# Moving the candidates' clamp from VectorE to GpSimd in a fused attention and product-key kernel

## The edit

The clamp becomes the last instruction of `candidates` on GpSimd. It waits there for the sums to be written, takes the one input `cand` and a constant, and writes `candc`. VectorE's `clamp_pairs` and its two calls are gone; its `first_pairs` still waits for the same semaphore.

```diff
@@ -358,6 +358,10 @@
                         rl[:, :, 1, b0:b1].unsqueeze(2).broadcast_to([P, H, na, nb]), ALU.add)
                     at += na * nb
                 ins.then_inc(S["cand"], 1)
+                gp.wait_ge(pc, 3)
+                gp.wait_ge(S["cand"], tl + 1)
+                G.tensor_scalar(candc[:, :, :], cand[:, :, :].bitcast(F32), LEAST, None,
+                                ALU.max).then_inc(S["clamp"], 1)
 
             def att_deviation(n, tiles):
                 gp.wait_ge(A["mv"], n)
@@ -637,11 +641,6 @@
                 for n in range(TPB):
                     last = V.bn_aggr(l_mv[:, n, :], l_st[:, n, :])
                 last.then_inc(F["mv"], 1)
-
-            def clamp_pairs(tl):
-                dv.wait_ge(S["cand"], tl + 1)
-                V.tensor_scalar(candc[:, :, :], cand[:, :, :].bitcast(F32), LEAST, None,
-                                ALU.max).then_inc(S["clamp"], 1)
 
             def first_pairs(tl):
                 dv.wait_ge(row_parts, 1)
@@ -776,8 +775,6 @@
                 if early:
                     weight_sum(kk, tp)
                 if list_on and k == 1:
-                    clamp_pairs(tl)
-                if list_on and k == 1:
                     first_pairs(tl)
                 if late_on:
                     dv.wait_ge(F["y"], t1 + 1)
@@ -799,8 +796,6 @@
                     att_token(b)
                 if next_on and k == 0 and not (isinstance(i, int) and i <= EAGER):
                     next_tokens(i, k)
-                if list_on and k == 0:
-                    clamp_pairs(tl)
                 if list_on and k == 0:
                     first_pairs(tl)
                     mark_pairs(tl)
```

## The program it belongs to

```python
# per token and head; K = 16, two key sets of 64 keys each
sc0, ix0 = jax.lax.top_k(s0, K)          # s0, s1: 64 scores of each half
sc1, ix1 = jax.lax.top_k(s1, K)
cs = (sc0[..., :, None] + sc1[..., None, :]).reshape(b, s, H, K * K)
ci = (ix0[..., :, None] + ix1[..., None, :]).reshape(b, s, H, K * K)
fs, pos = jax.lax.top_k(cs, K)           # the best 16 sums
fi = jnp.take_along_axis(ci, pos, axis=-1)
w = jax.nn.softmax(fs, axis=-1)
inner = jnp.einsum('bsd,bshkd->bshk', hidden_states, expert_down[fi])
out = jnp.einsum('bshk,bshko->bso', jax.nn.gelu(inner, approximate=False) * w, expert_up[fi])
```

## The kernel as it stood

| what | value |
|---|---|
| time, median of 3 executions | 434.75 us (434.71 to 436.69) |
| time of the profiled execution | 435.97 us |
| span of the profiled execution | 434.1 us |
| granted TensorE clock, mean | 0.786 |
| VectorE busy | 326.3 us, 75% |
| TensorE matmul busy | 285.0 us, 66% |
| GpSimd busy | 277.3 us, 64% |
| ScalarE busy | 179.8 us, 41% |

### Its profile

How to read it: one execution, slowest core, us unless ns; L and a number is a source line. 1 busy time by engine, 2 the same in 40 slices (tenths; PEclk the granted TensorE clock), 3 DMA queues, 4 the chain that set the end, 5 groups by cost and what they waited for, 6 DMA issues and landing times.

```text
span 434.1 us, 8293 instructions
## 1 busy us (share of the span) xinstructions
PE 285.0 (66%) x2641; PEld 215.8 (50%) x2641; DVE 326.3 (75%) x1452; ACT 179.8 (41%) x392; POOL 277.3 (64%) x314
## 2 busy tenths in 40 slices
PE   1876657678566678677967696779577754641461
PEld 0555435456455556555745475557555543541350
DVE  1771540668588988988899889988998889999830
ACT  1121125223525473537354735563546254642330
POOL 4574074448765876686668867885786778864400
PEclk9999967578558869885789698958886986665676
DMA  6210000000000000010001010001000110000111
GB/s 118 54 30 20 0 2 1 0 2 1 2 0 2 12 2 15 6 20 1 11 9 18 0 18 3 15 0 18 6 12 0 19 19 0 14 9 18 19 20 24
DMA packets 25360, 5.86 MB, mean 14 GB/s; under 512 B 19444, under 2 KB 24821, under 8 KB 25334
## 3 DMA queue, kind: packets, MB, share of 16 engines
q1 hardware_dynamic: 23988, 4.10, 5.4%
q0 software_dynamic: 512, 1.05, 1.0%
q10 hardware_dynamic: 834, 0.40, 0.4%
HBM read 3.44 MB, written 2.10 MB: 13 GB/s over the span
## 4 chain that ended last, share of the span: by engine, by line
DVE 34%; PE 29%; ACT 13%; POOL 11%; issue 10%; DMA 2%; DVEq 0%; POOLq 0%; ACTq 0%
DVE best L618 4%; PE pQ L1021 3%; ACT ohl L1110 3%; DVE key L784 3%; PE pB L959 3%; DVE win L650 2%; PE pS L1027 2%; PE pB L881 2%; DVE win L657 2%; PE pM L1034 2%; POOL q L392 2%; POOL q_rs L370 2%; PE pT L975 2%; ACT L1210 2%; ACT L1208 2%
## 5 line engine op out<-in xcount | busy, mean ns | idle before, releaser
L975 PE MATMUL pT<-ohl,ohw 128*32 128x64 f32 x1024 | 49.6, 374 | 38.4 <-ACT ohl L1110 38.4
L975 PEld LDWEIGHTS pT<-ohl,ohw 128*32 128x32 f32 x1024 | 44.4, 178 | 42.7 <-issue 29.1
L387 POOL TENSOR_TENSOR keym<-key,keylt 128x1024 f32<-128x1024 f32 x16 | 37.6, 2351 | 36.5 <-DVE keylt L627 36.5
L374 POOL TENSOR_TENSOR q_rn<-q_ss,mhalf_c 128x16 f32<-128x16 f32 x16 | 46.9, 2934 | 9.5 <-DVE q_ss L678 9.5
L1110 ACT ACTIVATE ohl<-ohlb 128x1024 f32<-128x1024 bf16 x32 | 32.0, 1046 | 33.5 <-DVE ohlb L730 33.5
L392 POOL TENSOR_TENSOR q<-q_r,b_sb 128x512 f32<-128x512 f32 x16 | 23.3, 1458 | 27.4 <-DVE q_r L745 27.4
L370 POOL TENSOR_TENSOR q_rs<-q_ss,mhalf_c 128x8 f32<-128x8 f32 x16 | 29.1, 1821 | 13.5 <-DVE q_ss L672 13.5
L623 DVE MAX8 best<-keym 128x8 f32<-128x64 f32 x256 | 35.4, 210 | 2.4 <-POOL keym L387 2.4
L1065 PE MATMUL pS<-kb,q_nT 64*128 64x128 f32 x256 | 28.2, 385 | 10.9 <-DVE q_r L745 8.0
L618 DVE MAX8 best<-key 128x8 f32<-128x64 f32 x256 | 33.9, 209 | 0.0
L356 POOL TENSOR_TENSOR cand<-rel 128x128 int32<-128x128 int32 (+4 forms) x80 | 32.4, 438 | 1.3
(11 more groups left out here) (190 smaller groups left out, 759.3 us busy)
## 6 DMA issues: line engine op xcount, KB each, us to landing
scratch<-sct SPq DMA_DIRECT2D x64, 16.0 KB, 1.9
wacc<-scratch SPq DMA_DIRECT2D x16, 64.0 KB, 1.8
out_dram<-res SPq DMA_DIRECT2D x16, 64.0 KB, 1.6
wqT_sb<-ffn_wqT_dram ACTq DMA_DIRECT2D x1, 256.0 KB
wx_sb<-wx_dram SPq DMA_DIRECT2D x1, 256.0 KB
h_all<-tok_dram,ids_sb POOLq DMA_INDIRECT x16, 2.6
wout_sb<-woutT_dram SPq DMA_DIRECT2D x1, 256.0 KB
wfxT_sb<-wfxT_dram SPq DMA_DIRECT2D x1, 256.0 KB
```

Source lines behind the costliest of these rows:

```text
L374: G.tensor_tensor(q_rn[:, :], q_ss2[:, :], mhalf_c[:, :], ALU.pow).then_inc(F["rn"], 1)
L387: G.tensor_tensor(keym[:, :, :], key[:, :, :], keylt[:, :, :], ALU.mult).then_inc(S["mask"], 1)
L975: last = T.matmul(pT[32 * j:32 * j + 32, c * GRP * LO:(c + 1) * GRP * LO], ohw[:, :, first:P:P // GRP], ohl[:, :, first:P:P // GRP].rearra ...
```

## Forecast, written ahead of the run

VectorE was taken as busiest, but the clamp's place as mostly not what the next step waits for. Slots 0.8 + pipeline ends 0.4 - gain 1.1 gave 0.1 us slower, 434.8 us, range 432.0 to 438.0.

## On the chip

New time over old: 1.0231, so slower.

| what | before | after |
|---|---|---|
| time, median of 6 executions each | 437.61 us (434.71 to 439.37) | 447.48 us (444.60 to 449.32) |
| ratio after / before | | 1.0231, 95% interval 1.0170 to 1.0291 |
| time of the profiled execution | 435.97 us | 449.32 us |
| span of the profiled execution | 434.1 us | 447.5 us |
| granted TensorE clock, mean | 0.786 | 0.772 |

The account below looks back on a forecast made before the run.

Parts of the forecast that it names:

- I put the new clamp at 0.6 us, with its wait for the sums: GpSimd's new clamp behind the candidate sums: 0.6 us including the wait, chosen from bounds of 1.09 us and 0.29 us.
- that is just hidden: k = 1 slots: GpSimd's powers slide about 0.2 us, within 0.30 us idle before the deviation; less idle slots allowed 0.1 us each.
- Nothing is gained there: k = 1 slots: first maxima wait for the clamp on either engine, ending about 248.7 on GpSimd against 248.75 on VectorE.
- its 1.22 us of idle time hold both the gain and the longer clamp: k = 0 slots: GpSimd's mask can start earlier, its 1.22 us idle time holding VectorE's 0.37 us gain and the longer clamp.
- perhaps 0.4 us: Ends of the pipeline: weights behind the candidates come 0.4 us later, costing perhaps 0.4 us.
- three slots, 1.1 us: k = 0 slots where TensorE is not late: VectorE's freed 0.37 us count, given three slots, 1.1 us gained.
- My strongest way to the slower side: Clamp costs near 1.09 us; each k = 1 slot 0.5 us late through the deviation, ramp slots likewise: about 439.5 us.

## Review

### Why the prediction was wrong

I had forecast 434.8 us, 0.1 us over before, with a range up to 438.0 us. Measured against the same kernel before, the change costs 2.3%, about 10 us.

**The main cause.** The clamp keeps GpSimd occupied for 1.43 us (0.16 of waiting and 1.27 of work) right behind the candidate sums, ahead of work that later steps wait for. With VectorE clamping as before and GpSimd merely doing the same clamp into an unread tile, the kernel took 447.01 us against 437.28 us, a ratio of 1.0223 (1.0182 to 1.0265); that is the change's 1.0231 (1.0170 to 1.0291) within the intervals. With an equal clamp in the k = 1 slots moved to the end of the slot, where GpSimd had idle time, the kernel took 436.76 us against 437.42 us, no difference that the interval shows; at its place behind the sums it took 441.95 us.

**The step that failed: "I put the new clamp at 0.6 us, with its wait for the sums".** It measured 1.43 us. Every idle time that was to hide the clamp was judged with this size, and three judgements fell with it: that the k = 1 slots just hide it, that the k = 0 slots hold it, and that the ends of the pipeline lose 0.4 us. I had bounds, a two-input product of the same 424 columns at 1.09 us and a one-input select of 128 columns at 0.29 us, and chose a value under even the select's time scaled by columns (0.285 x 424 / 128 = 0.94 us). The upper bound was none either: in this kernel one input and a constant take longer (1.27 us) than two inputs (1.08 us). The Trainium skill, GPSIMD Engine Reference, section 4.1 "Engine selection", says that GpSimd is about twice slower for two-input operations and with one input roughly at line rate. By that the clamp would have been the cheaper form; the measured 1.27 us against 1.08 us decide the other way, and so does the 0.37 us that VectorE took for the same clamp.

**The k = 1 slots: "that is just hidden".** I let the powers slide by 0.2 us into 0.30 us of idle time before the deviation that feeds the next layer norm. The mechanism was the right one and its size wrong: the powers begin 1.08 us later behind the sums (255.82 against sums that end at 254.31, before 248.54 against 248.11), the idle time is used up, and the stretch from the start of the sums to the deviation grew from 6.58 us to 7.27 us (6.80 to 7.34 us in the mean of six such slots). With the clamp on GpSimd in these slots alone the kernel took 5.7 us more (443.00 against 437.28 us).

**The k = 1 slots: "Nothing is gained there".** Right, and too mild: VectorE's maxima began 0.74 us after the sums and now begin 1.53 us after them (254.31 to 255.84 us), since a clamp of 1.27 us on GpSimd ends later than one of 0.37 us on VectorE.

**The k = 0 slots: "its 1.22 us of idle time hold both the gain and the longer clamp".** I took this idle time, ahead of GpSimd's mask of the keys, to be room for the clamp. It was not enough. The 1.43 us pushed the mask of the candidates into VectorE's comparison of the keys, where it takes 2.06 us instead of 1.08 us. 1.43 + 0.98 = 2.41 us against some 1.2 us of idle time leave 1.2 us, and the mask of the keys and the powers that scale the queries come late by about that. With the clamp on GpSimd in these slots alone the kernel took 5.4 us more (442.67 against 437.28 us); 5.4 us over eight slots are 0.7 us each, so not all of the 1.2 us reach the end. By the arithmetic the lengthened mask matters more than the clamp's own overhang (1.43 - 1.22 = 0.21 us); no run had one without the other.

**The ends of the pipeline: "perhaps 0.4 us".** I had put the later weights of the softmax, behind the candidates, at that much in all. The closing end alone cost about ten times as much in the profiled executions. From the start of the twelfth tile's sums to the start of the sixteenth's it was 72.16 us before (331.59 to 403.75) and is 76.34 us after (340.17 to 416.51), 4.2 us more over four slots; from the first to the twelfth it is 6.7 us more over eleven. With VectorE clamping as before and GpSimd clamping into an unread tile the last four slots took 76.21 us, so GpSimd's clamp is enough for this too. Why these slots pay more than the earlier ones was not tested.

**The gain: "three slots, 1.1 us".** I had let the time that VectorE gets back drain, in the other slots, into its wait of 1.08 us for TensorE. In the change no gain is seen, for the kernel in which VectorE still makes all its clamps is as slow; but 1.1 us is less than the intervals resolve. With no clamp on either engine the kernel took 432.90 against 437.28 us, 4.4 us less. So there was more to be had than I argued, if GpSimd does not pay for it; how much of the 4.4 us is VectorE's freed time, and how much the shorter way from sums to maxima, stays open.

**The other side.** My strongest way to the slower side had each k = 1 slot late by 0.5 us for a clamp of 1.09 us, in all 439.5 us. That is the mechanism which came true for half of the loss. The k = 1 slots grew by 0.54 us in the mean, close to its 0.5 us. What it lacked was the longer clamp, the k = 0 slots with their collision, and the full size of the loss at the ends.

### What to carry to other kernels

An operation moved to a less busy engine is paid where it stands in that engine's stream: compare its full duration there with the idle time before the next operation that someone waits for, not with the engine's busy share (64% here, and still 10 us lost). The same eight clamps cost nothing at the end of a slot and over 4 us a few operations earlier. If no row has the very form on the new engine, take the longest neighbouring row as the least to reckon with (here even that, 1.09 us, fell short of 1.27 us), and ask what the shifted neighbours will then run alongside.

### What the runs showed of the hardware

- One input and a constant on GpSimd took 1.27 us for 128x424, both as maximum of floats or integers and as a product (1.28 us), and 0.80 us for 128x212; the two-input product `candm` took 1.08 us for 128x424. VectorE's clamp took 0.37 us.
- Operations of GpSimd came in two lengths, 0.98 us apart, by what VectorE did as they began. `candm` took 2.06 us where it began inside `keylt` (241.60 to 243.34 us after the change) and about 1.1 us in the k = 1 slots; `q_rs`, on 8 columns, took 2.61 us where it began inside `ohlb` and 1.63 us elsewhere, in the kernel before as well. VectorE's side grew too: this `keylt` took 1.74 us, where 1.22 us is its usual length, and this `ohlb` 2.28 us instead of about 1.2 us. These two groups make up 4.8 us (22.8 - 20.9 and 24.2 - 21.3) of the 9.6 us by which VectorE's operations became slower.
- The two engines took turns in these places. `keylt` began inside GpSimd's `q_n` (241.21 to 242.26) and ended 1.08 us after it; `ohlb` began inside `keym` (244.25 to 246.59) and also ended 1.08 us after it; `candm` ended 0.94 us after `keylt` (243.34 to 244.28). In the eight traces every `keylt` or `ohlb` that began more than 0.15 us before the end of a `q_n`, `keym` or `candm` ended 1.07 to 1.09 us after it, however early it had begun, and every `candm` inside a `keylt` ended 0.93 to 0.95 us after that. The step of 0.98 us fits this picture: each of GpSimd's longer operations began 1.1 to 1.2 us before the end of VectorE's, and so always waited about as long. Not every overlap did this: with the extra clamp in the k = 1 slots, an `ohlb` (239.51) that began inside `q_rs` (239.04) took its usual 1.20 us, and `q_rs` its 1.64 us.
- The Trainium skill, GPSIMD Engine Reference, section 8 "Key points", says that GpSimd shares its SBUF interfaces with VectorE and contends with VectorE instructions that have two SBUF inputs or run in a two-port mode. The trace agrees in so far as `keylt` and `ohlb` read two inputs and took turns with GpSimd's operations.
